# Causal attention and top-2 experts: the diagonal blocks of the row maximum leave TensorE's mask matmuls for the exponentials' ring, ScalarE, GpSimd and VectorE

### Which function is being tuned?

```python
q = q * f; k = k * f                       # f: one factor per position and channel
att = jnp.einsum('bhqd,bhkd->bhqk', q, k) * (1.0 / math.sqrt(HD))
att = jnp.where(causal, att, jnp.finfo(att.dtype).min)
att = jax.nn.softmax(att, axis=-1)         # exact: the maximum of each row is subtracted
y = jnp.einsum('bhqk,bhkd->bhqd', att, v)
...
x = _layernorm(x + attention(x)); x = _layernorm(x + moe(x))
```

### What was edited?

The 1024 mask matmuls, their two mask tiles and the transfers that set those up go. The max fills end before the diagonal block: 32 a unit instead of 40. The 8x4 diagonal blocks of a unit become 8 banks of 2 tiles by 2 heads in the ring of the exponentials, each filled by four 128-column matmuls; ScalarE copies each bank to SBUF, GpSimd masks two banks at a time with one affine select over 128x1024, and VectorE takes the maxima of these 1024 columns in one reduction. The unit ends with two small minima instead of one. Some GpSimd jobs move to later groups.

```diff
-    for i in range(TILES):
-        keys = P * (i + 1)
+    for i in range(1, TILES):
+        keys = P * i
...
+DIAG_PAIR_AT = [1, 5, 9, 14]
+NSQUARE = len(DIAG_PAIR_AT)
...
+    items = [("max", n) for n in range(NMAX)]
+    for d, at in enumerate(DIAG_PAIR_AT):
+        items[2 * at:2 * at] = [("diag", 2 * d), ("diag", 2 * d + 1)]
...
+SQUARE_LAG = 4
+SQUARE_SLOTS = 2
...
+        def mask_square(n, slot):
+
+            wait_apart(pool, CONSTS_IN, (diag_copied, 2 * n + 2))
+            view = square[:, slot, :, :, :].rearrange("p t h k -> p (t h) k")
+            pool.affine_select(out=view, in_=view, compare_op=ALU.is_ge, fill=MASKED, base=0,
+                               pattern=[[0, 2 * HQ], [-1, P]], channel_multiplier=1).then_inc(diag_masked, 1)
...
+        def copy_diag(u, f, s):
...
+                act.wait_ge(diag_taken, u * NSQUARE + d - SQUARE_SLOTS + 1)
+            act.wait_ge(diag_full, n + 1)
+            act.activation(square[:, d % SQUARE_SLOTS, :, head_slice([1 - f % 2, 3 - f % 2]), :],
+                           ring_exp[s % RING_EXP][:, :].rearrange("p (t h k) -> p t h k", t=2, k=P),
+                           ACT.Copy).then_inc(diag_copied, 1)
...
+        def reduce_square(u, parity, d):
+
+            dve.wait_ge(diag_masked, u * NSQUARE + d + 1)
+            dve.tensor_reduce(neg[:, parity, 2, :, 2 * d:2 * d + 2].rearrange("p h t -> p t h"),
+                              square[:, d % SQUARE_SLOTS, :, :, :], AX.X, ALU.max, negate=True).then_inc(diag_taken, 1)
...
+                two_pieces = slice(BANK // P + 1, TILES)
+                late = neg[:, q % 2, 2, :, two_pieces]
+                dve.tensor_tensor(late, late, neg[:, q % 2, 1, :, two_pieces], ALU.min).then_inc(neg_late, 1)
+                dve.wait_ge(neg_late, u + 1)
+                whole = neg[:, q % 2, 0, :, :]
+                dve.tensor_tensor(whole, whole, neg[:, q % 2, 2, :, :], ALU.min).then_inc(neg_done, 1)
...
-                if diag:
-
-                    for f in range(2):
-                        last = pe.matmul(out[:, w - P:w], mask_l[r:r + HALF, f, :], mask_r[r:r + HALF, f, :],
-                                         start=False, stop=f == 1)
...
+        def fill_diag(q, f, s, taken):
+
+            if taken:
+                kind, count = taken
+                pe.wait_ge(exp_done if kind == "exp" else diag_copied, count)
+            r = HALF * (1 - f % 2)
+            rows = slice(r, r + SHIFT_ROW)
+            for t in range(2):
+                cols = slice(P * (2 * (f // 2) + t), P * (2 * (f // 2) + t + 1))
+                for pair in range(PAIR):
+                    last = pe.matmul(ring_exp[s % RING_EXP][:, P * (PAIR * t + pair):P * (PAIR * t + pair + 1)],
+                                     q_st[rows, q, pair, cols], k_st[rows, q, pair, cols], start=True, stop=True)
+            last.then_inc(diag_full, 1)
```

More of the change, by code:

```diff
@@ L91, with score_items, first_tile @@
 NMAX = len(MAX_FILLS)
-FIRST_OF_CHUNK = [min(n for n, f in enumerate(MAX_FILLS) if P * f[0] >= BANK * c) for c in range(T // BANK)]
+DIAG_PAIR_AT = [1, 5, 9, 14]
+NSQUARE = len(DIAG_PAIR_AT)
+def score_items():
+    items = [("max", n) for n in range(NMAX)]
+    for d, at in enumerate(DIAG_PAIR_AT):
+        items[2 * at:2 * at] = [("diag", 2 * d), ("diag", 2 * d + 1)]
+    return items
+ITEMS = score_items()
+NITEMS = len(ITEMS)
+NDIAGFILL = 2 * NSQUARE
+SQUARE_LAG = 4
+SQUARE_SLOTS = 2
+def first_tile(item):
+    kind, n = item
+    return MAX_FILLS[n][0] if kind == "max" else 2 * (n // 2)
+FIRST_OF_CHUNK = [min(m for m, item in enumerate(ITEMS) if P * first_tile(item) >= BANK * c) for c in range(T // BANK)]
 NG = len(GROUPS)
@@ L121, with item_beside, exp_ring_order, diag_before @@
 AHEAD = 12
-assert NMAX == NEXP
+assert NITEMS == NEXP
 assert AHEAD % 2 == 0 and all(f % 2 == 0 for f in FILLS)
 def taken_before(u, k, ring):
-    return u * NEXP + (k - ring if k >= ring else max(j for j in range(NEXP) if j % ring == k) - NEXP) + 1
-def max_fill_beside(b, q, k):
-    d, n = (1, k + AHEAD) if k + AHEAD < NMAX else (2, k + AHEAD - NMAX)
+    return u * NMAX + (k - ring if k >= ring else max(j for j in range(NMAX) if j % ring == k) - NMAX) + 1
+def item_beside(b, q, k):
+    d, m = (1, k + AHEAD) if k + AHEAD < NITEMS else (2, k + AHEAD - NITEMS)
     if isinstance(b, int) and b == B - 1 and q + d >= QUADS:
         return None
-    return b + (q + d) // QUADS, (q + d) % QUADS, n
+    return b + (q + d) // QUADS, (q + d) % QUADS, m
+def exp_ring_order():
+    order = []
+    for k in range(NEXP):
+        m = (k + AHEAD) % NITEMS
+        here = [("exp", k)]
+        if ITEMS[m][0] == "diag":
+            here.insert(0 if k % 2 else 1, ("diag", k))
+        order += here
+    return order
+RING_ORDER = exp_ring_order()
+NRING = len(RING_ORDER)
+DIAG_AT_START = NDIAGFILL + sum(kind == "diag" for kind, _ in ITEMS[:AHEAD])
+assert NRING % RING_EXP == 0
+def diag_before(u, s):
+    return DIAG_AT_START + u * NDIAGFILL + sum(kind == "diag" for kind, _ in RING_ORDER[:s])
+def ring_user_before(u, s):
+    late = isinstance(u, int) and u >= QUADS * B - 2
+    p, before = s - RING_EXP, u
+    if p < 0:
+        p, before = p + NRING, u - 1
+    while late and RING_ORDER[p][0] == "diag" and item_beside(B - 1, before - QUADS * (B - 1), RING_ORDER[p][1]) is None:
+        p -= RING_EXP
+        if p < 0:
+            p, before = p + NRING, before - 1
+    if isinstance(u, int) and before < 0:
+        p0 = p - NRING
+        return "diag", DIAG_AT_START + p0 + 1
+    kind, k = RING_ORDER[p]
+    return (kind, before * NEXP + k + 1) if kind == "exp" else (kind, diag_before(before, p) + 1)
 SIDE = [
@@ L243, in attention @@
     k_st = sb("k_st", [P, QUADS, PAIR, T], F32R)
-    neg = sb("neg", [P, 2, 2, HQ, TILES], F32)
+    square = sb("square", [P, SQUARE_SLOTS, 2, HQ, P], F32)
+    neg = sb("neg", [P, 2, 3, HQ, TILES], F32)
     shift = sb("shift", [P, 2 * 2, PARTS, PAIR, TILES], F32)
@@ L310, in attention @@
     fixed_rows = [sem(f"fixed_rows{q}") for q in range(QUADS)]
-    masks_in = sem("masks_in")
+    neg_first = sem("neg_first")
+    diag_full = sem("diag_full")
+    diag_copied = sem("diag_copied")
+    diag_masked = sem("diag_masked")
+    diag_taken = sem("diag_taken")
+    neg_late = sem("neg_late")
     w_qkv_in = sem("w_qkv_in")
@@ L382, in _ @@
             sp.dma_start(dst[:, :], src).then_inc(const_in, 16)
-        def set_fixed_rows():
-            sp.wait_ge(const_set, 8)
-            for g in range(2):
-                for f in range(2):
[L389 to L392, removed]
         def fixed_rows_of(q):
@@ L473, in unit @@
                 stack(b + 1, 0)
-        set_fixed_rows()
+        sp.wait_ge(const_set, 4)
         sp.wait_ge(cleared[0], 2)
@@ L513, in _ @@
         pool.memset(ident[:, :], 0.0).then_inc(const_set, 1)
-        pool.memset(causal[:, :], 0.0).then_inc(const_set, 1)
+        pool.memset(ones_f[:, :], 1.0).then_inc(const_set, 1)
         pool.memset(minus_half[:, :], -0.5).then_inc(const_set, 1)
@@ L519, in _ @@
                            pattern=[[-1, P]], channel_multiplier=1).then_inc(const_set, 1)
[L520 to L524, removed]
         def low_part(b, which, c):
@@ L583, in unit @@
                     mask_weights(u, g)
+                for k in range(FILL0[g], FILL0[g] + FILLS[g]):
+                    item = item_beside(b, q, k)
+                    if item and ITEMS[item[2]][0] == "diag" and ITEMS[item[2]][1] % 2:
+                        n = (4 * item[0] + item[1]) * NSQUARE + ITEMS[item[2]][1] // 2
+                        mask_square(n, ITEMS[item[2]][1] // 2 % SQUARE_SLOTS)
                 if g == 7 and not absent(b, q, "mt+"):
@@ L587, in unit @@
                     scatter(b - 1, SCATTERS[q, g])
-                if q == 1 and g == 8 and not absent(b, q, "q0+"):
-                    low_part(b + 1, CHUNKS[3][1], CHUNKS[3][0])
+                if q == 1 and g in MIDDLE_PARTS and not absent(b, q, "q0+"):
+                    c, which = CHUNKS[MIDDLE_PARTS.index(g)]
+                    low_part(b + 1, which, c)
                 if g == 3:
@@ L593, in unit @@
                         copy_v(b, 3, vfill_at(b))
-                    if q == 1 and not absent(b, q, "q0+"):
-                        for c, which in CHUNKS[:3]:
-                            low_part(b + 1, which, c)
                     if q == 2:
@@ L601, in unit @@
                             .then_inc(x_res_sum, 1)
-                    if q == 3 and not absent(b, q, "v0+"):
-                        for p in range(3):
-                            copy_v(b + 1, p, side_at(b, q, "v1+"))
+                if (q, g) == (3, 6) and not absent(b, q, "v0+"):
+                    for p in range(3):
+                        copy_v(b + 1, p, side_at(b, q, "v1+"))
                 if (q, g) == INVERSE_STD[0]:
@@ L621, in _ @@
             copy_v(0, q, START.index("v1+"))
+        for n in range(NSQUARE):
+            mask_square(n, n % SQUARE_SLOTS)
```

(131 more changed lines are left out.)

4 lines of the change are left out of this document (removed).

### What does the profiler show before the change?

The page is one execution under the profiler, slowest core; times in us unless marked ns, Lnnn a source line. Parts: engine busy times, 40 slices in busy tenths (PEclk is TensorE's granted clock), DMA queues, the critical chain, the costliest instruction groups (busy, mean ns, idle before and its releaser), DMA issues. The chain is left out here.

```text
span 826.3 us, 17904 instructions
## 1 busy us (share of the span) xinstructions
PE 701.9 (85%) x5614; PEld 446.7 (54%) x5614; DVE 524.8 (64%) x1310; ACT 450.1 (54%) x942; POOL 301.6 (36%) x393
## 2 busy tenths in 40 slices
PE   4999999999999998999989999999611999999900
PEld 2665555555545554554545545543411999999900
DVE  5887888878988786888868869860250122222246
ACT  3026776666577664656756646678300555555415
POOL 6011232221225633123543312164262355555566
PEclk9559999999999997999989969999755999999955
DMA  3414115304304423120550411000134977777474
GB/s 107 75 26 84 53 25 71 64 18 75 92 3 76 93 41 71 39 80 9 83 103 13 72 41 52 2 29 21 45 107 126 321 245 223 225 229 227 125 179 126
DMA packets 64245, 76.40 MB, mean 92 GB/s; under 512 B 8205, under 2 KB 50959, under 8 KB 64160
## 3 DMA queue, kind: packets, MB, share of 16 engines
q1 hardware_dynamic: 54720, 63.71, 31.5%
q0 software_dynamic: 4544, 8.47, 3.3%
q10 hardware_dynamic: 4896, 3.15, 1.5%
HBM read 43.88 MB, written 14.76 MB: 71 GB/s over the span
## 5 line engine op out<-in xcount | busy, mean ns | idle before, releaser
L669 ACT ACTIVATE pt<-ring_exp 128x512 f32<-128x512 f32 (+2 forms) x640 | 321.5, 558 | 222.2 <-PE ring_exp L1059 219.7
L759 DVE TENSOR_REDUCE neg<-ring_max 128x1 f32<-128x512 f32 (+3 forms) x640 | 370.1, 631 | 74.8 <-PE ring_max L1043 55.7
L1038 PE MATMUL ring_max<-k_st,q_st 62*128 62x512 f32 (+3 forms) x768 | 276.1, 440 | 20.3 <-DVE neg L759 11.9
L1059 PE MATMUL ring_exp<-q_st,k_st 64*128 64x512 f32 (+3 forms) x768 | 250.1, 418 | 8.7 <-DMA q_st<-shift_t 4.3
L1038 PEld LDWEIGHTS ring_max<-k_st,q_st 62*128 62x128 f32 x768 | 137.1, 202 | 106.0 <-DVE neg L759 87.9
L1075 PE MATMUL o_bank<-pt,v_aug 128*32 128x512 f32 (+3 forms) x1536 | 171.8, 521 | 9.0 <-ACT o_t L677 4.3
L1059 PEld LDWEIGHTS ring_exp<-q_st,k_st 64*128 64x128 f32 x768 | 130.2, 193 | 71.1 <-ACT pt L669 44.1
L560 POOL TENSOR_SCALAR_AFFINE_SELECT pt<-pt 128x512 f32<-128x512 f32 x128 | 81.2, 636 | 213.0 <-ACT pt L669 212.8
L1043 PE MATMUL ring_max<-mask_r,mask_l 64*128 64x128 bf16 x1024 | 137.2, 236 | 0.0
L1320 POOL DMA_INDIRECT y_dram<-y_gated,dest_i x78 | 76.7, 983 | 80.7 <-DVE y_gated L1402 68.8
L1397 DVE TENSOR_TENSOR y_sum<-yp,w 128x256 f32<-128x256 f32 x39 | 16.6, 425 | 112.9 <-PE yp L1470 112.9
(11 more groups left out here) (130 smaller groups left out, 442.5 us busy)
## 6 DMA issues: line engine op xcount, KB each, us to landing
w<-in_w_all SPq DMA_DIRECT2D x39, 578.0 KB, 4.4
xin<-rows_dram SPq DMA_DIRECT2D x39, 130.0 KB, 2.6
rows<-x_dram SPq DMA_DIRECT2D x16, 256.0 KB, 3.0
q_st<-high SPq DMA_DIRECT2D x60, 64.0 KB
k_st<-high SPq DMA_DIRECT2D x60, 64.0 KB
q_st<-qk SPq DMA_DIRECT2D x60, 64.0 KB
k_st<-qk SPq DMA_DIRECT2D x60, 64.0 KB
x_res<-in_x SPq DMA_DIRECT2D x4, 512.0 KB, 4.1
```

Of the source, the lines that this page charges most:

```text
L669: act.activation(pt[:, slot, head_slice(heads), 0:w], ring_exp[(FILL0[g] + k) % RING_EXP][:, 0:len(heads) * w] .rearrange("p (h w) -> p h ...
L759: dve.tensor_reduce(neg[:, q % 2, piece, head_slice(heads), i], ring_max[n % RING_MAX][:, 0:len(heads) * w].rearrange("p (h w) -> p h w", ...
L1038: last = pe.matmul(out, q_st[rows, q, h // 2, P * i:P * (i + 1)], k_st[rows, q, h // 2, k0:k0 + w], start=True, stop=not diag)
L1059: last = pe.matmul(ring_exp[s % RING_EXP][:, place * w:(place + 1) * w], k_st[rows, q, h // 2, P * j:P * (j + 1)], q_st[rows, q, h // 2, q ...
```

### How long did it take before?

| | |
|---|---|
| three runs | 826.94, 833.74, 835.45 us |
| profiled execution, its own time | 828.14 us |
| span of its trace | 826.3 us |
| TensorE matmul (PE) busy | 701.9 us, 85% |
| VectorE (DVE) busy | 524.8 us, 64% |
| ScalarE (ACT) busy | 450.1 us, 54% |
| GpSimd (POOL) busy | 301.6 us, 36% |
| mask matmuls of the maximum (L1043) | 1024, 236 ns mean, up to two at once |

### Faster or slower?

New time over old: 1.0964, so slower.

Four runs of the changed kernel took 903.14 to 914.52 us, median 907.04, beside 831.58 us before: ratio 1.0964, 95% interval 1.092 to 1.1007.

A forecast was written before the change was run, and what follows sets the result against it. TensorE was taken as the bound where fills carry masks, VectorE where they are wide. Of 3 to 4 us a unit won, half lost to the ring, about 1.6 stays, 26 us over 16 units: 808 us, range 786 to 836.

The forecast's parts named there:

- TensorE gains 3 to 4 us a unit from the masks: TensorE in attention: removing 64 mask matmuls a unit, 7.4 us busy, was estimated to win it 3 to 4 us.
- The step that failed: Mask matmuls run partly beside exp fills on other rows, so half of their 7.4 us a unit was taken as gain.
- the other bound: VectorE bounds where fills are wide; it stays at about 26 us a unit, so at most 67 us can be won.
- the 124 us that were read as four units: The profile's attention stretch, taken as four units of 31 us each, from which the figures for one unit came.
- the shared ring eats half of the gain: Around each pair of diagonal banks the ring of three holds TensorE; about 1.6 us a unit of gain stays.
- The sum: Around diagonal banks: ScalarE's activations set against the unit's steps, with half of TensorE's gain taken as lost.
- ScalarE's four activations of 2.4 us against 1.6 us of two steps: Around each pair of diagonal banks ScalarE needs 2.4 us where two steps last 1.6 us, so the ring holds TensorE.
- GpSimd and VectorE stay harmless because they aren't full: In attention, GpSimd gets 5.1 us a unit on top of 10.7, VectorE stays at about 26; GpSimd doesn't become the bound.
- VectorE's busy time: VectorE keeps its elements, with four fewer reductions and one more small minimum, staying at about 26 us a unit.
- The prediction's sentence on the slow side: Shared ring stalls by more than the masks cost, say 5 us a unit against 3.5 won: about 858 us; slower 0.14.
- the masks queued behind GpSimd's scatters: Diagonal masks waiting in GpSimd's queue help stall the shared ring; part of the 858 us slow case, slower 0.14.

### Why was the prediction wrong?

**The main cause.** The prediction was 808 us, some 26 us faster; the kernel took 907.04. The diagonal blocks were moved from a ring in which VectorE's reduction of a bank at once freed its place for the next max fill into the exponentials' ring of three banks, and on from there to a copy by ScalarE, a select by GpSimd and a late reduction by VectorE. TensorE then waits longer, and its clock falls more often. With the same narrow diagonal banks in the maximum's ring, reduced straight from PSUM and without masks, the kernel took 818.07 us (1.3% faster than before); with them in the exponentials' ring, still reduced straight by VectorE, 856.93 us (2.4% slower); with the copies, selects and late reductions, 907.04 us (9.6% slower). So some 3.7 points are the shared ring (by the intervals 2.4 to 5.0) and some 7.2 the detour behind it (6.0 to 8.5), of which select and reduction make 6: with both cut to an eighth the changed kernel took 859.0 us (3.6% slower).

**That TensorE gains 3 to 4 us a unit from the masks** was right in direction and some three times too large. With the mask matmuls merely left out the kernel took 811.4 us, 2.0% less: 17 us, about 1 us for each of the 16 units (by the interval 0.2 to 1.9). The step that failed took half of the busy time of the mask matmuls as TensorE's gain. TensorE's busy time did fall, by 2.3 us a unit. VectorE was the other bound beside it, as the prediction said, and took part of that back: TensorE's waits for the maximum's reductions rose from 87.9 to 106.8 us when the masks went. A smaller slip: the 124 us that were read as four units hold 149 of their 160 reductions, so the figures for one unit are some 7% low.

**That the shared ring eats half of the gain** named the right place and the wrong size. The sum was made from averages, ScalarE's four activations of 2.4 us against 1.6 us of two steps. Adding only ScalarE's time, as copies for which no bank waits, cost 1.9 points without the shared ring and 0.8 with it, neither clear of the intervals. What costs is the bank: TensorE's waits for this ring were 44.1 us before, 45.2 us with the diagonal banks in the other ring, and 97.8 us in the shared ring, with or without ScalarE's copies. The ring of the maximum gives part of that back: over both rings the waits rose from 151 to 175 us between the kernels of 818.07 and 856.93 us, and the time at 1.2 GHz from 61 to 109 us. These two kernels also differ in some GpSimd jobs that come later; TensorE waits for GpSimd for about 3 us in each, but no run moved those jobs alone.

**That GpSimd and VectorE stay harmless because they aren't full** was wrong; the detour stood at nothing in the sum. VectorE's busy time was right (524.8 us before, 526.3 after). But with select and reduction of each square cut to one block the changed kernel took 859.0 us, although the copies and the ring were as they had been. It is not VectorE's amount of work: the kernel that reduces the diagonal banks straight from PSUM spends 84.3 us on it, the changed one 77.5. Reductions taken at once empty a bank; reductions of a square keep VectorE for 1211 ns while max banks stand full. And in the steps of the diagonal banks VectorE has no bank to reduce: in 15 of the 16 units it stands there before the copy of the next unit's transposed maxima, 30.9 us in all:

```profile
DVE shift_t L909 <- PE side L1226: 30.9, 15, 2.4
```

Before it was 2.9 us, with straight reductions 2.1. The place of the reductions is a small part: moving three of four reductions of a unit into the steps without a max fill gave 2.5 points back. Another part, by the trace, is GpSimd. VectorE and GpSimd in the changed kernel, then TensorE after it:

```profile
273.28 1.15 DVE L1000 TENSOR_TENSOR place<-place,hot 128x64 f32<-128x64 f32 x1
...
275.13 2.48 DVE L848 TENSOR_REDUCE neg<-ring_max 128x1 f32<-128x512 f32 x4
...
273.26 1.09 POOL L619 TENSOR_SCALAR_AFFINE_SELECT square<-square 128x1024 f32<-128x1024 f32 x1
...
275.88 0.55 PE L1139 MATMUL ring_max<-k_st,q_st 62*128 62x512 f32 x1 [1.50 <-DVE neg L848]
```

The product of 64 columns belongs to the routing, a side job. Before and after, over the run:

```profile
L890 DVE TENSOR_TENSOR place<-place,hot 128x64 f32<-128x64 f32 x8 | 1.8, 219 | 0.0
```

```profile
L1000 DVE TENSOR_TENSOR place<-place,hot 128x64 f32<-128x64 f32 x8 | 7.3, 913 | 0.0
```

It takes 1.15 us here and ends within 0.1 us of the select; the max fills wait behind it, TensorE stands for 1.50 us, and at 276 us its clock falls to 1.2 GHz for 14 us. With the short select the same product took 313 ns, without selects of squares 219 ns. The Trainium skill, "SBUF — State Buffer", section "Who interferes with whom", states that a VectorE instruction with two SBUF inputs contends with a GpSimd instruction that reads SBUF; by that rule the trace agrees, 1.15 against 0.22 us.

The product itself grew by less than 6 us in all, but what follows it is more. In the changed kernel's attention TensorE stood twelve times for 1.1 to 1.5 us until VectorE had taken a maximum: six times behind this product at its 1.15 us, three times behind the reduction of a square, and three times behind the statistics of the layer norm, where it does so in the kernel before as well. Within 4 us after each of the six the clock fell, and it stayed low for 10 to 14 us, 72 us together; of the three behind a square one was followed by a fall, of 3.6 us. With the reductions moved all six were there still; with the short select, and with straight reductions, none was. The clock falls near that product without the long wait too: five times within 8 us behind it in the kernel with the short select, 41 us together. So an estimate from these rows: 7.7 us of waits, and between 72 - 41 and 72 us at the lower level at a loss of 0.45 us each (see below), make 22 to 40 us of the detour's 60. How much is this lock, and how much the long reductions, no run separated.

**The clock was in no term of the sum.** Attention grew by 80 us, and the time at 1.2 GHz in it from 41 to 176 us. The same eight matmuls of a value product in the changed kernel's timeline of TensorE, at the lower and at the higher level:

```profile
241.13 1.93 PE L1201 MATMUL o_bank<-pt,v_aug 128*32 128x512 f32 x8 [0.16 <-ACT o_t L764]
...
255.44 1.07 PE L1201 MATMUL o_bank<-pt,v_aug 128*32 128x512 f32 x8
```

They took 1.93 us for 1.07, a loss of 1 - 1.07/1.93 = 0.45 us for each us at the lower level; if TensorE had paced every such stretch, 135 us more would have cost 60 us, an estimate that is an upper bound. Ten of the 18 falls come within 4 us after TensorE waited 1.1 to 1.5 us for VectorE's maxima, and two more at a wait for something else; six have no such wait ahead of them. Nor does the wait decide it alone: without masks five waits of 1.1 us for the maxima were followed by no fall. It is not, in the main, the missing columns: without masks and without the shared ring the clock was low for 51 us, and with 1024 matmuls put back into the changed kernel still for 143 us, at 915.1 us. The Trainium skill, "TensorE: Matmul & The Clock Gate", section "What's actually happening", says that the throttled state is the default and activity releases it; the trace agrees in so far as 12 of the 18 falls come with a wait of TensorE. How the loss divides between the waits and the slower clock that they bring was not isolated.

The prediction's sentence on the slow side (a stalled ring, 858 us) had the mechanism of the shared ring, and the kernel with that ring alone took 856.93 us, which is luck in the size. Of the masks queued behind GpSimd's scatters, its other ground, the trace shows little: VectorE waited 2.2 us for the selects. It had nothing of the late reductions and of the clock, and slower was given one chance in seven.

### What carries over to other kernels?

Before moving work into a ring that another stream already uses, count the banks that want a place within two or three steps, not the busy time of the engine that empties them: two extra banks in a ring of three cost 3.7% here with no extra work (818.07 against 856.93 us). A lighter load on the bounding engine is worth only what the next bound leaves (17 us for 1024 matmuls left out), while each new wait of it can be paid twice, once as time and once as clock. Work that is moved to engines "with room" should be looked at in the order of those engines' queues: what stands behind a 1.1 or 1.2 us instruction, and who waits for that.

### What did the runs show of the hardware?

- A 64-column VectorE product of two SBUF tiles went from 219 ns to 1.15 us when it met a GpSimd select of 1091 ns, and both ended within 0.1 us.
- A GpSimd select of 128x1024 took 1091 ns, less than twice the 636 ns of 128x512 on the exponentials; a select of 128x128 took 294 ns.
- Once the clock had fallen, it stayed at 1.2 GHz for up to 17 us, though TensorE was then busy nearly all the time (8.00 of 8 us in the changed kernel, for example):

```profile
214.00:222.00 8.00, 8.00 (x36) 3.57 (x28) 5.06 (x28) 3.23 (x6) 0.46 (x2) 0.50 0.11 33
```
